# FFN products moved into the states' PSUM bank, states issued before the norms, batch work and head reordered in a linear-attention layer with gated FFN

## What was changed

- The FFN products (gate, up, down) go to b_t instead of b_n. The sums over earlier chunks (except the first ones of batch 0) and the turned result go to b_n instead of b_t.
- On PE the states are issued before the norms; the FFN product waits for the lo part of the states instead of the squared norms, which are waited for after the states' product.
- On DVE the residual moves from the end of t = 2 to the start of t = 3, the split of the sums from the ends of t = 5 and 6 to the starts of t = 5 and 7, the layer norm's statistics from the start of t = 5 to the later part of t = 4, 5 and 6. On ACT the hi part of the hidden layer moves ahead of the weights' copies.
- In the head, GpSimd fills the chunk rows with 4 selects in place of 12, and squares, norms and the scaling of the output weights stand elsewhere; the scaled output weights are made on GpSimd instead of DVE. In the last two iterations DVE makes the second head's w_lo instead of GpSimd.

```diff
+        def sums_bank(b, half):
+            return b_t if b == 0 and half == 0 else b_n
...
 # GpSimd, head
+            for g in range(4):
+                rows = chunk_rows[32 * g:32 * g + 32]
+                pool.affine_select(out=rows, in_=rows, compare_op=ALU.not_equal, base=0,
+                                   fill=-W_SCALE if g % 2 == 0 else W_SCALE, pattern=[[-1, 3], [0, P]],
+                                   channel_multiplier=1).then_inc(rows_filled, 1)
             for c in range(3):
                 if some(c):
-                    pool.wait_ge(rows_filled, 6 * (c + 1))
-                for g in range(4):
...
+                    pool.wait_ge(rows_filled, 10 + 2 * c)
...
 # GpSimd, body
+                    if first and t == 1:
+                        pool.wait_ge(col_step, 6)
+                        pool.tensor_tensor(wo_t[:, :, :], wo_s[:, :, :],
...
                     if u + 2 < PAIRS:
                         invert_norms(u + 2)
-                    split_weights(u, 1)
+                        split_weights(u, 1)
...
-                    if t == 5 and b + 2 < NB:
+                    if t == 6 and b + 2 < NB:
                         ln_rstd_of(b + 2)
...
 # PE: ffn_gate, ffn_up and ffn_down alike
-                split_product(b_n[:, :], tile(wg_p, f), x_of(b)).then_inc(gate_h_ps, 1)
+                split_product(b_t[:, :], tile(wg_p, f), x_of(b)).then_inc(gate_h_ps, 1)
...
 # PE, body
                     scores(u)
+                    if t == 0 and first:
+                        pe.wait_ge(vs_lo_ready, 1)
+                    if t == 0 and not first:
+                        pe.wait_ge(gate_ready, b)
                     if t in (1, 3, 5):
                         pe.wait_ge(silu_h_ready, NF * b + (t + 1) // 2)
                     if t in (2, 4, 6):
                         pe.wait_ge(hidden_ready, NF * b + t // 2)
-                    if t == 0 and not first:
-                        pe.wait_ge(gate_ready, b)
-                    if more:
-                        norms(n)
+                    states(u, half, pair, NP * b + (4 if t < 4 else 8))
+                    if t == 1 and first:
+                        pe.wait_ge(vs_lo_ready, 2)
                     if t == 3 and not first:
                         pe.wait_ge(out_ready, b)
                     if t == 4 and not last:
                         pe.wait_ge(xc_lo_ready, b + 2)
-                    if t in (0, 1) and first:
-                        pe.wait_ge(vs_lo_ready, t + 1)
-                    if t in (6, 7) and not last:
-                        pe.wait_ge(vs_lo_ready, 2 * b + t - 3)
-                    states(u, half, pair, NP * b + (4 if t < 4 else 8))
+                    if t in (5, 7) and not last:
+                        pe.wait_ge(vs_lo_ready, 2 * b + (t + 1) // 2)
+                    if more:
+                        norms(n)
...
                     if more:
                         spread_norms(n)
-                    if more:
-                        pe.wait_ge(norm_sq_ready, n + 1)
+                    if t != 6:
+                        pe.wait_ge(state_lo_ready, u + 1)
...
                     sums_before(u)
                     attend_before(u)
+                    if more:
+                        pe.wait_ge(norm_sq_ready, n + 1)
...
-                    if t in (5, 6) and not last:
-                        sum_values(b + 1, t - 5)
+                    if t in (4, 6) and not last:
+                        sum_values(b + 1, t // 2 - 2)
...
 # ACT, body
                         copy_outputs(u - 1)
+                    if t in (2, 4, 6):
+                        hidden_hi(b, t // 2 - 1)
                     copy_weights(u, 0)
                     copy_state(u)
...
-                    if t in (5, 6) and not last:
-                        copy_sums(b + 1, t - 5)
-                    if t in (2, 4, 6):
-                        hidden_hi(b, t // 2 - 1)
+                    if t in (4, 6) and not last:
+                        copy_sums(b + 1, t // 2 - 2)
...
 # DVE, body
                         mix(b - 1)
-                    if t == 5 and b + 2 < NB:
-                        ln_statistics(b + 2)
-                        ln_moments(b + 2)
+                    if t == 3 and not first:
+                        add_residual(b - 1)
+                    if t in (5, 7) and not last:
+                        split_sums(b + 1, t // 2 - 2)
                     make_weights(u, 0)
                     if more:
                         reduce_norms(n)
                     make_weights(u, 1)
                     split_state(u)
+                    if not more:
+                        split_last_weights(u)
                     if more:
                         norms_of_heads(n)
...
+                    if t in (4, 5) and b + 2 < NB:
+                        ln_statistics(b + 2, range(2 * t - 8, 2 * t - 6))
+                    if t == 6 and b + 2 < NB:
+                        ln_moments(b + 2)
                     if more:
                         split_q(n)
                         split_k(n)
                     if first and t == 0:
                         split_sums(0, 1)
-                        ln_statistics(1)
-                        ln_moments(1)
+                        scale_columns()
                     if first and t == 1:
-                        scale_columns()
-                    if t == 2 and not first:
-                        add_residual(b - 1)
+                        scale_output()
                     if t == 3 and not last:
                         split_xc(b + 1)
-                    if t in (5, 6) and not last:
-                        split_sums(b + 1, t - 5)
```

More of the change, by code:

```diff
@@ L505, in _ @@
                                        pattern=[[0, 1]], channel_multiplier=1).then_inc(rows_filled, 1)
-            pool.wait_ge(rows_filled, 24)
+            pool.wait_ge(rows_filled, 16)
             pool.tensor_copy(chunk_pick[:, :, :], chunk_rows[:, :, :]).then_inc(rows_ready, 1)
@@ L515, in _ @@
                     (wd_p[1][:, :, :], wd[:, :, :], wd_p[0][:, :, :].bitcast(F32)))):
+                if i == 0:
+                    invert_norms(0)
                 if i == 2:
-                    invert_norms(0)
+                    invert_norms(1)
                 pool.wait_ge(ffn_hi_ready, i + 1)
                 pool.tensor_tensor(lo, w, hi, ALU.subtract).then_inc(ffn_lo_ready, 1)
-            invert_norms(1)
+            ln_rstd_of(1)
             pool.wait_ge(wo_in, 32)
@@ L529, in body @@
                     u = b * NP + t
+                    if first and t == 1:
+                        pool.wait_ge(col_step, 6)
+                        pool.tensor_tensor(wo_t[:, :, :], wo_s[:, :, :],
+                                           col_down[:, :].bitcast(F32).rearrange("p (o d) -> p o d", o=1)
+                                           .to_broadcast([P, NP, D]), ALU.mult).then_inc(wo_t_ready, 1)
                     if t in (3, 5, 7):
@@ L534, in body @@
                         invert_norms(u + 2)
-                    split_weights(u, 1)
+                        split_weights(u, 1)
                     if not (first and t == 0):
                         outputs_lo(u - 1)
-                    if t == 0 and first:
-                        ln_rstd_of(1)
                     if t == 0 and not first:
@@ L685, in ffn_gate @@
             def ffn_gate(b, f):
-                split_product(b_n[:, :], tile(wg_p, f), x_of(b)).then_inc(gate_h_ps, 1)
+                split_product(b_t[:, :], tile(wg_p, f), x_of(b)).then_inc(gate_h_ps, 1)
             def ffn_up(b, f):
-                split_product(b_n[:, :], tile(wu_p, f), x_of(b)).then_inc(up_ps, 1)
+                split_product(b_t[:, :], tile(wu_p, f), x_of(b)).then_inc(up_ps, 1)
             def ffn_down(b):
@@ L694, in ffn_down @@
                     pe.wait_ge(hid_lo_ready, b * NF + f + 1)
-                    mm = split_product(b_n[:, :], [w[:, f, :] for w in wd_p], (hid_hi[:, f, :], hid_lo[:, f, :]),
+                    mm = split_product(b_t[:, :], [w[:, f, :] for w in wd_p], (hid_hi[:, f, :], hid_lo[:, f, :]),
                                        start=(f == 0), stop=(f == NF - 1))
@@ L709, in sum_xn @@
                     for c in range(3):
-                        mm = pe.matmul(b_t[:, 0:P], part[:, c, :], before_chunk[:, c, :],
+                        mm = pe.matmul(sums_bank(b, 0)[:, 0:P], part[:, c, :], before_chunk[:, c, :],
                                        start=(i == 0 and c == 0), stop=(i == 1 and c == 2), skip_group_check=True)
@@ L716, in sum_values @@
                 pe.wait_ge(xc_lo_ready, b + 1)
-                split_product(b_t[:, :], (xc_hi[:, :], xc_lo[:, :]), [w[:, halves[half]] for w in wv_p])\
+                split_product(sums_bank(b, half)[:, :], (xc_hi[:, :], xc_lo[:, :]), [w[:, halves[half]] for w in wv_p])\
                     .then_inc(vs_ps, 1)
@@ L722, in turn_mixed @@
                 for c in range(C):
```

(44 more changed lines are left out.)

## The computation

```python
xn = layernorm(x)                                   # x: (16, 512, 128)
q, k, v = heads(xn @ Wq.T), heads(xn @ Wk.T), heads(xn @ Wv.T)
q = q / max_over_tokens(norm(q)); k = k / max_over_tokens(norm(k))   # per batch and head
num = cumsum(v) + einsum('bhnd,bhnde->bhne', q, cumsum(k x v))
den = arange(1, n + 1) + einsum('bhnd,bhnd->bhn', q, cumsum(k))
s = merge_heads(num / den) @ Wo.T + bo
h = silu(xn @ wg.T) * (xn @ wu.T)                   # integer weights times 1/127
g = silu(h @ wd.T)
out = x + s * g
```

## Baseline

| | before |
|---|---|
| device time, median of 3 (lowest, highest) | 1064.74 us (1056.86, 1066.03) |
| the profiled execution: its time, its span | 1059.96 us, 1058.2 us |
| busy: PE, DVE, ACT, POOL | 964.8 us (91%), 795.9 us (75%), 740.0 us (70%), 650.4 us (61%) |
| PE busy, window 0 to 45 us (head) | 45.00 us: 28.53 |
| PE busy, window 500 to 564 us | 64.00 us: 59.45, granted clock 1.00 |
| PE busy, window 1000 to 1058 us (tail) | 58.00 us: 44.59 |

### Its profile

The page is one execution under the profiler, slowest core; times in us unless marked ns, Lnnn a source line. Parts: engine busy times, 40 slices in busy tenths (PEclk is TensorE's granted clock), DMA queues, the critical chain, the costliest instruction groups (busy, mean ns, idle before and its releaser), DMA issues.

```text
span 1058.2 us, 38216 instructions
## 1 busy us (share of the span) xinstructions
PE 964.8 (91%) x15054; PEld 588.8 (56%) x15054; DVE 795.9 (75%) x1817; ACT 740.0 (70%) x1345; POOL 650.4 (61%) x672
## 2 busy tenths in 40 slices
PE   4789999999999999999999999999999999999986
PEld 1455555555555555555555555555555555555554
DVE  6877787777778787777777777787777778777762
ACT  5666776767777776777677777777777777677661
POOL 7465665665665665756656666666666566575563
PEclk9889999999999999999999999999999999999996
DMA  4233343535334343344535445253533435343341
GB/s 132 37 68 64 69 89 63 99 54 99 67 67 98 55 99 64 78 84 62 95 61 99 63 69 94 58 104 58 100 66 63 99 59 99 63 79 73 62 81 40
DMA packets 288818, 80.18 MB, mean 76 GB/s; under 512 B 262016, under 2 KB 288256, under 8 KB 288640
## 3 DMA queue, kind: packets, MB, share of 16 engines
q1 hardware_dynamic: 288640, 77.73, 40.1%
HBM read 11.08 MB, written 4.19 MB: 14 GB/s over the span
## 4 chain that ended last, share of the span: by engine, by line
issue 31%; POOL 30%; PE 24%; DVE 12%; ACT 1%; DMA 1%; POOLq 0%; SPq 0%; ACTq 0%
POOL w_lo L436 13%; POOL o_lo L442 6%; POOL norm_inv L429 5%; DVE weights L1112 4%; PE b_s L639 4%; PE b_s L667 3%; PE b_n L560 2%; PE b_n L606 2%; DVE b_n L1129 2%; PE b_n L561 2%; PE b_n L562 2%; POOL hid_lo L447 1%; DVE q_lo L1141 1%; DVE o L1124 1%; PE b_s L660 1%
## 5 line engine op out<-in xcount | busy, mean ns | idle before, releaser
L436 POOL TENSOR_TENSOR w_lo<-weights,w_hi 128x512 f16<-128x512 f32 x256 | 296.2, 1157 | 378.3 <-ACT w_hi L903 371.4
L1112 DVE SCALAR_TENSOR_TENSOR weights<-b_s,causal 128x512 f32<-128x512 f32 x256 | 176.7, 691 | 72.2 <-PE b_s L639 70.6
L903 ACT ACTIVATE w_hi<-weights 128x512 f16<-128x512 f32 x256 | 160.3, 626 | 73.2 <-DVE weights L1112 73.2
L872 ACT ACTIVATE q_sq<-b_q 128x512 f32<-128x512 f32 x127 | 75.8, 597 | 131.4 <-PE b_q L562 131.3
L1141 DVE SCALAR_TENSOR_TENSOR q_lo<-b_q,norm_inv,q_hi 128x512 f16<-128x512 f32 x127 | 95.4, 751 | 80.6 <-ACT q_hi L884 80.6
L442 POOL TENSOR_TENSOR o_lo<-o,o_hi 128x512 f16<-128x512 f32 x127 | 147.2, 1159 | 0.0
L667 PE MATMUL b_s<-v_hi,w_hi 128*128 128x66 f16 x1024 | 120.2, 194 | 0.4 <-POOL w_lo L436 0.4
L667 PE MATMUL b_s<-v_lo,w_hi 128*128 128x66 f16 x1024 | 119.8, 193 | 0.0
L667 PE MATMUL b_s<-v_hi,w_lo 128*128 128x66 f16 x1024 | 119.0, 193 | 0.0
L1102 DVE SCALAR_TENSOR_TENSOR v_lo<-b_x,v_hi 128x512 f16<-128x512 f32 x126 | 87.1, 692 | 41.0 <-ACT v_hi L896 40.8
L639 PE MATMUL b_s<-q_hi,k_hi 64*128 64x128 f16 x1024 | 94.9, 219 | 19.3 <-DVE o L1124 17.8
(11 more groups left out here) (233 smaller groups left out, 2910.1 us busy)
## 6 DMA issues: line engine op xcount, KB each, us to landing
x_in<-X SPq DMA_DIRECT2D x16, 256.0 KB, 4.0
x_res<-X SPq DMA_DIRECT2D x16, 256.0 KB, 3.7
out<-out_sb SPq DMA_DIRECT2D x16, 256.0 KB, 2.7
k_tok<-k_hi SPq DMA_TRANSPOSE x128, 2.3
k_tok<-k_lo SPq DMA_TRANSPOSE x128, 2.4
oT_hi<-o_hi SPq DMA_TRANSPOSE x127, 2.8
oT_lo<-o_lo SPq DMA_TRANSPOSE x127, 2.9
wv<-WvT SPq DMA_DIRECT2D x1, 512.0 KB, 3.8
```

The costliest lines, as they stand in the source:

```text
L436: pool.tensor_tensor(w_lo[:, h], weights[:, h], w_hi[:, h], ALU.subtract).then_inc(w_lo_ready[h], 1)
L872: act.activation(q_sq[:, :], q_bank(n), ACT.Square).then_inc(q_sq_ready, 1)
L903: act.activation(w_hi[:, h], weights[:, h], ACT.Copy).then_inc(w_hi_ready[h], 1)
L1112: dve.scalar_tensor_tensor(out=weights[:, h], in0=b_s_both[:, h].rearrange("p (c q) -> p c q", c=C), scalar=W_SCALE, in1=causal_all, op0=A ...
```

## Timing with the edit

New time over old: 1.0397, so slower.

The changed kernel takes 1101.56 us (median of 4 runs, 1100.23 to 1102.38) against 1060.8 us of the kernel before on the same chip (the median of 4 runs too, one more than in the table before): ratio 1.0397, 95% interval 1.0367 to 1.0427. It is slower by 4%.

The account below looks back on a forecast made before the run. PE, busy in 91% of the span, was taken to set the pace. A net loss of 1.6 us times 16 batches adds 26 us: 1064.74 + 26 - 5 is about 1086 us, range 1045 to 1110.

Parts of the forecast that it names:

- The states take 0.64 us: On PE, states issued ahead of the norms: the norms end about 0.6 us later, and DVE idles for that.
- The FFN product starts 0.4 us later: On PE, each iteration: release by the states would give about 0.15 us, yet the FFN starts 0.4 us later.
- Over 8 iterations, 3.4 us per batch: The later FFN start on PE, over the 8 iterations of a batch: a loss of 3.4 us.
- Moved batch work gives back 1.8 us per batch: Splits, residual and statistics leave the busy end of DVE's iterations: 1.8 us saved per batch, only part being exposed.
- Head and end give back about 5 us: The kernel's head and end: perhaps 5 us given back over the whole run.
- The strongest way to the other side: PE's waits absorb later norms, DVE work frees more: about 1035 us; faster by over 1% had chance 0.25.

## Looking back

### Why the prediction was right in direction and 16 us short

It said 1086 us, range 1045 to 1110, slower by over 1% at 0.62; the measured time is 1101.56 us.

The main cause of the loss is the order on PE: the states are issued before the norms, so the norms end later, and VectorE, whose program takes the norms' maximum ahead of the second head's weights and of the states' lo part, idles about 0.54 us in each iteration (68.5 us in all, 8.5 us before). PE then waits for that lo part. With the norms put first again and all else of the change kept, the kernel took 1057.2 us, 44.4 us less; with only the order changed in the kernel before, it took 1099.8 us, 41.1 us more than the 1058.7 us of the kernel before beside it.

- *The states take 0.64 us, so the norms and all behind them on VectorE come 0.6 us later.* Right: the idle time measured 0.55 us in an iteration.
- *The FFN product starts 0.4 us later, though its wait is released 0.15 us earlier in the chain.* Right: on the mean it starts 2.81 us instead of 2.42 us after the first weights, 0.39 us later; at t = 2, the iteration that the prediction read, 0.30 us. With the norms first and the new release kept it is 2.31 us, so the release alone is worth 0.1 us. (The wait in the kernel before, which the prediction spread as 0.24 us over 76 iterations, was 66 waits of 0.28 us.) That the delay goes through VectorE's order was shown by making both heads' weights ahead of the norms' maximum: with PE's new order kept the time fell to 1053.5 us.
- *Over 8 iterations, 3.4 us per batch.* Somewhat too much. Putting the norms first took the mean batch of 8 iterations from 65.97 to 63.36 us, 2.6 us, and 2.95 us (64.56 to 61.61 us) with the layer norm's moments at the start of t = 6. In one undisturbed batch the second pair differs by 3.59 us (64.49 and 60.90 us), near the forecast; the mean is less, in part because PE in the faster kernel waits 5.0 us in 600 us for the DMA that turns the outputs' lo part, and only 0.6 us in the slower.
- *Moved batch work gives back 1.8 us per batch.* This step failed: with the norms first, and so without the order's cost, the mean batch was 63.36 us against 63.00 us before, 0.36 us longer and not 1.8 us shorter. The step took all of the moved pieces for relief, and one was a burden: the layer norm's moments went from the start of t = 5 to the place ahead of the lo part of q (q_lo) in t = 6, while GpSimd works. Two of their operations then took 1.06 and 1.12 us instead of 0.16 us, q_lo came late, and the next projection waited about 1.1 us once per batch. Moving only the moments to the start of t = 6 took 20.8 us off the changed kernel (1080.7 us), 1.4 us per batch; with the norms first it took 23.5 us off (1057.2 to 1033.7 us), 1.75 us per batch. The rest of the batch work, the banks and the FFN's earlier release together did give 63.00 - 61.61 = 1.4 us per batch, most of it in t = 2, 5 and 6 (0.32, 0.45 and 0.66 us in an undisturbed batch), which the moved pieces had left; no run parts them.
- *Head and end give back about 5 us.* Near: the first three iterations took 26.9 us instead of 31.0 us, and from the first weights of the last pair to the end it was 17.1 us instead of 17.8 us.
- *The strongest way to the other side, 1035 us, with PE's wait gone and the batch work's exposed time saved.* It didn't come about, since the later norms were not absorbed; they cost 44.4 us. With the norms first and the moments at the start of t = 6 the kernel took 1033.7 us: there PE's wait is nearly gone (1.1 us in 600 us for the states' lo part, 18.4 us for the squared norms before) and the batch work's time is saved.

In sum, part by part: 1058.3 us before; 24.6 us less by the banks, the other batch work and the head (1033.7); 23.5 us more by the moments (1057.2); 44.4 us more by the order (1101.6). Taken in the other order the moments are 20.8 us and PE's order 47.0 us. How much of the moments' part is their place ahead of q_lo, and how much the GpSimd work beside them, was not tested apart; the rows speak for the GpSimd work, since without the two long operations the moments would have ended at about 551.44 us, before the hi part of q that q_lo needs too (551.64 us).

That the forecast came within 16 us is partly luck. Over 16 batches the failed step made it about 35 us too low (1.8 + 0.36 us per batch), and the order's cost, taken as 3.4 instead of 2.6 us, about 13 us too high.

### What to carry to other kernels

Before two groups of matmuls are exchanged, follow each result to the engine that takes it: an engine that works in program order passes a delay of 0.6 us on to everything behind the operation that waits, and PE may wait for something else that stands there. The cheap cure is often on that other engine; here making both heads' weights ahead of the norms' maximum on VectorE took off as much as putting PE's order back (1101.6 to 1053.5 us). And batch work that is moved into a gap must be priced at the new place, by what runs beside it: seven operations of 0.16 us cost 1.4 to 1.75 us per batch.

### What the runs showed of the hardware

A VectorE operation on 128x4 elements of SBUF could take the time of the GpSimd instruction beside it. In the kernel with the norms first, the held operations were others of the same moments; the timeline of its t = 6:

```profile
469.85 1.16 POOL L439 TENSOR_TENSOR w_lo<-weights,w_hi 128x512 f16<-128x512 f32 x1
...
469.89 1.13 DVE L1074 TENSOR_TENSOR ln_gap<-ln_stats 128x4 f32<-128x4 f32 x1
470.95 0.15 DVE L1076 TENSOR_TENSOR ln_sum<-ln_stats 128x4 f32<-128x4 f32 x1
...
470.96 1.16 POOL L445 TENSOR_TENSOR o_lo<-o,o_hi 128x512 f16<-128x512 f32 x1
...
471.02 1.12 DVE L1078 TENSOR_TENSOR ln_dev<-ln_stats 128x4 f32<-128x4 f32 x1
472.18 0.16 DVE L1081 SCALAR_TENSOR_TENSOR ln_gap<-ln_gap 128x4 f32<-128x4 f32 x1
```

There L1074 and L1078 end at 471.02 and 472.14 us, as w_lo and o_lo do (471.01 and 472.12 us), and L1081, which took 1.06 us in the changed kernel, takes 0.16 us once both have ended. In each of the two kernels the same two operations are long in all 14 batches that have them. So in these runs it was the moment of issue beside GpSimd's instructions, not the operation, that decided.

The Trainium skill, "SBUF — State Buffer", section "Who interferes with whom", says that a VectorE instruction with two SBUF inputs contends with a GpSimd instruction that reads SBUF, that a 2-port mode (which a tensor_scalar can enter) contends too, and that the one issued second blocks until the first has finished. The trace agrees: 1.13 us for L1074 beside w_lo, 0.16 us for the same line with GpSimd idle, in the kernel with the moments at the start of t = 6. L1086, a tensor_scalar with one SBUF input, took 1.12 us beside o_lo in the changed kernel; no run here shows in which mode it ran. One thing doesn't fit as simply: in the changed kernel the first three of the moments' operations ran in 0.16 us while GpSimd's small inversion of the norms is shown as running (550.22 to 550.91 us); GpSimd's spans are rough, and no run here decides that.
